# Graph network with relations and attention: the mask of self-edge messages moved to PSUM, the pick moved two tiles back

## The diff under test

The mask own_hot is copied once, after the first tile of layer 0, from SBUF to PSUM (own_mask, in ps_place, which the er products of layer 0 used before), and add_own_messages reads it there. The call for tile t-1 in tile t, after the first middle group or at the tile's end, becomes a call for tile t-2, between stage_this_tail and start_tile. The last two tiles are picked after the loop.

```diff
--- before.py
+++ after.py
@@ -261,6 +261,7 @@
         ps_place = ps("ps_place", [P, 512])
         mix = [ps_mix[:, 128 * i:128 * i + 128] for i in range(4)]
         ps_er = [ps_z[:, 0:H + D], ps_place[:, 0:H + D]]
+        own_mask = ps_place[:, 0:T * R].rearrange("p (t r) -> p t r", r=R)
         wgt = ps_cnt[:, 0:17 * H].rearrange("p (k h o) -> p k h o", h=H, o=1)
 
 
@@ -1474,8 +1475,8 @@
                     dve.wait_ge(s_rows, n_rows)
                     dve.reg_add(n_rows, n_rows, 1)
                     v.tensor_tensor(own_rows[:], rows[0][:, :, 0:D],
-                                    own_hot[:, bass.ds(t, 1), :].rearrange("p o (r f) -> p (o r) f", f=1
-                                                                           ).to_broadcast([P, R, D]), ALU.mult
+                                    own_mask[:, bass.ds(t, 1), :].rearrange("p o (r f) -> p (o r) f", f=1
+                                                                            ).to_broadcast([P, R, D]), ALU.mult
                                     ).then_inc(s_own_rows, 1)
                     dve.wait_ge(s_own, n_own)
                     dve.wait_ge(s_own_rows, n_masked)
@@ -1557,19 +1558,22 @@
             n_f = counter(dve, "v_fuse", (L - 1) * T + 1)
             n_T = counter(dve, "v_T", 1)
             n_last = counter(dve, "v_last_tile", 0)
+            n_picked = counter(dve, "v_picked", 0)
 
             def tile(l, t, first=False):
                 n, pairs, in_first = load_slots(dve, t)
                 in_tail = bits(dve, n, PAIR - 1)
                 stage_this_tail(t, in_tail, in_first)
+                if not first and l < L - 1:
+                    with dve.If(t > 1):
+                        add_own_messages(l, dve.snap(n_picked, min_val=0, max_val=T - 1))
+                        dve.reg_add(n_picked, n_picked, 1)
                 start_tile(l, t)
                 group("H", first=True, meanwhile=lambda: stage_next_head(t), own_gathered=l == 0)
                 if not first:
                     epilogue(l, dve.snap(n_last, min_val=0, max_val=T - 1))
                 with dve.If(in_first > 1):
                     group("M1")
-                    if not first:
-                        add_own_messages(l, dve.snap(n_last, min_val=0, max_val=T - 1))
                     with dve.If(in_first > 2):
                         group("M2")
                         with dve.If(in_first > 3):
@@ -1598,9 +1602,6 @@
                 if first:
                     merge_halves(l)
                 else:
-                    if l < L - 1:
-                        with dve.If(in_first < 2):
-                            add_own_messages(l, dve.snap(n_last, min_val=0, max_val=T - 1))
                     dve.reg_add(n_last, n_last, 1)
                 end_tile(t)
 
@@ -1612,10 +1613,16 @@
                     dve.wait_ge(s_er, 1)
                 both_halves_of_er()
                 dve.reg_mov(n_last, 0)
+                dve.reg_mov(n_picked, 0)
                 tile(l, 0, first=True)
+                if l == 0:
+                    dve.wait_ge(s_er, T)
+                    v.tensor_copy(own_mask, own_hot[:]).then_inc(s_own_type, 1)
+                    dve.wait_ge(s_own_type, 2)
                 with dve.Fori(1, T) as t:
                     tile(l, t)
                 epilogue(l, T - 1)
+                add_own_messages(l, T - 2)
                 add_own_messages(l, T - 1)
```

## The computation

```python
def _L0_gnn_ref(feat, src, dst, etype, temporal_weight, W_rel, b_rel, W_loop, W_gat, attn_l, attn_r, b_gat, W_fuse, b_fuse, W_gate, b_gate):
    N, E, D, R, H, L = (30000, 15000, 128, 16, 4, 3)
    ...
    for l in range(L):
        ht = jnp.einsum('nd,rdo->nro', h, W_rel[l])
        msg = ht[src, etype]
        h_rel = jax.ops.segment_sum(msg, dst, num_segments=n)
        h_rel = h_rel + h @ W_loop[l] + b_rel[l]
        z = (h @ W_gat[l]).reshape(n, H, DH)
        el = jnp.sum(z * attn_l[l], axis=-1)
        er = jnp.sum(z * attn_r[l], axis=-1)
        e = jax.nn.leaky_relu(el[src] + er[dst], 0.2)
        m = jax.ops.segment_max(e, dst, num_segments=n)
        ex = jnp.exp(e - m[dst])
        denom = jax.ops.segment_sum(ex, dst, num_segments=n)
        alpha = ex / denom[dst]
        h_gat = jax.ops.segment_sum(alpha[:, :, None] * z[src], dst, num_segments=n)
        h_gat = h_gat.reshape(n, D) + b_gat[l]
        hc = jnp.concatenate([h_rel, h_gat], axis=1) @ W_fuse + b_fuse
        ...
        h = jax.nn.relu(hc)
    return h
x = _layernorm(x + _L0_gnn_ref(x, src, dst, ...), axis=-1)
```

## Baseline

| | |
|---|---|
| median of 3 runs | 3562.57 us (3561.27 to 3563.65) |
| profiled execution, time | 3565.3 us |
| its span | 3563.6 us |
| VectorE busy | 2690.2 us (75%) |
| GpSimd busy | 2508.9 us (70%) |
| TensorE matmuls busy | 685.9 us (19%) |
| ScalarE busy | 431.6 us (12%) |
| chain that ended last | GpSimd 37%, issue 31%, VectorE 17%, DMA 7% |
| own_rows multiply, L1476 | 50 times, 2283 ns each |
| own_sum reduction, L1483 | 50 times, 3578 ns each |

### One profiled run, no edit

The page is one execution under the profiler, slowest core; times in us unless marked ns, Lnnn a source line. Parts: engine busy times, 40 slices in busy tenths (PEclk is TensorE's granted clock), DMA queues, the critical chain, the costliest instruction groups (busy, mean ns, idle before and its releaser), DMA issues.

```text
span 3563.6 us, 18787 instructions
## 1 busy us (share of the span) xinstructions
PE 685.9 (19%) x1897; PEld 369.1 (10%) x1897; DVE 2690.2 (75%) x3453; ACT 431.6 (12%) x813; POOL 2508.9 (70%) x2595
## 2 busy tenths in 40 slices
PE   8932111112222221111111111122000000000000
PEld 5421000001111110000000000011000000000000
DVE  7637877888777874787888877787577788877786
ACT  3530111111111111011111111111000000000000
POOL 1457777777777764777777777775677777777766
PEclk9975555555555555555555555555555555555555
DMA  7774444444444453444444444454344333333332
GB/s 272 311 238 128 133 142 150 149 147 147 142 143 145 142 160 102 127 143 132 149 149 148 148 139 137 143 160 142 106 107 107 106 106 107 106 107 107 105 99 78
DMA packets 140988, 499.73 MB, mean 140 GB/s; under 512 B 43525, under 2 KB 50250, under 8 KB 131362
## 3 DMA queue, kind: packets, MB, share of 16 engines
q0 software_dynamic: 127776, 438.20, 41.9%
q1 hardware_dynamic: 13186, 61.26, 4.5%
HBM read 334.80 MB, written 164.52 MB: 140 GB/s over the span
## 4 chain that ended last, share of the span: by engine, by line
POOL 37%; issue 31%; DVE 17%; DMA 7%; PE 4%; POOLq 2%; DVEq 1%; SPq 1%; ACT 1%; ACTq 0%
POOL meta_nat L614 16%; POOL late L614 13%; POOL scratch L614 6%; DVE own_sum L1483 3%; DVE acc L1439 3%; DMA late<-table,stage_mid 3%; DVE late L1435 2%; DMA meta_nat<-table,stage_head 2%; DVE own_rows L1476 2%; PE ps_table L918 1%; DVE meta_nat L1435 1%; DMA scratch<-table,stage_tail 1%; DVE scratch L1435 1%; PE ps_cnt L951 1%; POOLq L389 1%
## 5 line engine op out<-in xcount | busy, mean ns | idle before, releaser
L614 POOL DMA_INDIRECT meta_nat<-table,stage_head x1200 | 1195.0, 996 | 390.5 <-issue 368.3
L614 POOL DMA_INDIRECT late<-table,stage_mid x624 | 591.7, 948 | 190.1 <-issue 187.4
L614 POOL DMA_INDIRECT scratch<-table,stage_tail x579 | 547.8, 946 | 226.0 <-issue 223.8
L1057 PE MATMUL ps_mix<-ident,hr 128*128 128x128 f32 x75 | 35.6, 475 | 2162.3 <-DVE hg L1463 2162.3
L816 ACT ACTIVATE ps_cnt<-logit 128x68 f32<-128x68 f32 x183 | 42.3, 231 | 2824.7 <-DVE logit L1421 2824.7
L1439 DVE TENSOR_REDUCE acc<-meta_nat 128x132 f32<-128x2244 f32 x75 | 306.6, 4088 | 7.7
L1429 DVE TENSOR_REDUCE acc<-meta_nat 128x128 f32<-128x2048 f32 (+1 forms) x75 | 288.2, 3843 | 0.0
L1081 PE MATMUL ps_table<-wrel,hT 128*128 128x512 f32 x400 | 268.2, 833 | 0.0
L1057 PEld LDWEIGHTS ps_mix<-ident,hr 128*128 128x128 f32 x75 | 13.7, 182 | 2210.9 <-DVE hg L1463 2210.9
L1439 DVE TENSOR_REDUCE acc<-scratch 128x132 f32<-128x2112 f32 (+1 forms) x69 | 213.5, 3094 | 7.1
L1429 DVE TENSOR_REDUCE acc<-scratch 128x128 f32<-128x2048 f32 (+1 forms) x69 | 208.9, 3028 | 8.8
(11 more groups left out here) (261 smaller groups left out, 1920.2 us busy)
## 6 DMA issues: line engine op xcount, KB each, us to landing
table<-rows SPq DMA_DIRECT2D x25, 2080.0 KB, 7.1
meta_nat<-table,stage_head POOLq DMA_INDIRECT x1225, 2.8
late<-table,stage_mid POOLq DMA_INDIRECT x624, 2.8
scratch<-table,stage_tail POOLq DMA_INDIRECT x579, 2.8
meta<-meta_ranked SPq DMA_DIRECT2D x1, 2449.5 KB, 15.1
wrel<-in_L_gnn_W_rel POOLq DMA_DIRECT2D x2, 1024.0 KB, 13.3
meta_nat<-in_x SPq DMA_DIRECT2D x1, 832.0 KB, 19.6
table<-rows,stage_id POOLq DMA_INDIRECT x50, 7.8
```

The costliest lines, as they stand in the source:

```text
L614: pool.indirect_dma_start(out=slots[b][:, k, :], out_offset=None, in_=table[l % 2], in_offset=bass.IndirectOffsetOnAxis(ap=index, axis=0)) ...
L1057: pe.transpose(mix[0], hr[:], ident[:])
```

## Measured

The edit saved 2.9% of the run time.

The changed kernel took 3459.53 us (median of 4 runs, 3456.71 to 3462.93), the kernel before 3563.11 us beside it: a ratio of 0.9709, 95% interval 0.9692 to 0.9726, so 103.6 us less. The span of the profiled execution is 3461.3 us.

A forecast was written before the change was run, and what follows sets the result against it. GpSimd, issuing gathers without pause, bounds the two layers where the change acts. Held gathers -57, tail index waits -22, layer ends -8, branch and mask copy +2 sum to -85 us: 3478 us, range 3455 to 3512 us.

The forecast's parts named there:

- The held gathers: Beside VectorE's multiply of two SBUF inputs, gathers take 1.91 us instead of 0.95; the mask in PSUM gives -57 us.
- The waits for the tail's indices: Tiles without a middle group: GpSimd idles 2.62 us for indices behind the pick; picking after staging gives -22 us.
- The layer ends: Ends of layers: the closing chain loses one pick, about 4 us each, -8 us.
- The way to the other side: Tiles without middle group: 6.25 us before head group delays buffer and next indices, +144 us, near 3650 us; slower 0.03.
- the later head group: Head group, delayed by the pick now ahead of it: fits into VectorE's waits, no cost in the sum.
- The 2 us put down for one more branch and the copy of the mask: On VectorE: one branch more and copying the mask once, +2 us.

## Afterwards

### Why the prediction was right, and where its sizes were off

The prediction said 3478 us, in a range of 3455 to 3512 us; the kernel went from 3563.11 to 3459.53 us. The direction and both mechanisms held. The size was 103.6 us against 85 forecast: three terms were too small, one was put at nothing, and that the two main terms depend on each other was not seen.

**Main cause.** GpSimd bounds layers 0 and 1, in which the pick runs, and the change takes away both ways in which VectorE's pick of self-edge messages (multiply and sum) held it up. With both inputs in SBUF, the multiply held the gather that started beside it: 60.5 us over 46 gathers inside the loops, and 4.1 us over 3 stores at the layer ends. Where a tile has no middle group, GpSimd waited for the tail's indices, staged only behind the pick: 43.4 us in 20 waits. That they are waits for the indices shows in 19 of the 20: the gather starts 1.46 to 1.49 us after the cast that stages them, however early GpSimd was ready. After the change the two are 0 and 0.7 us. With only the mask in PSUM the kernel was 31 us faster, with only the move 35 us, with both 103.6 us: 38 us (within about 10 us, from the three intervals) come only from the two together.

**The held gathers: step right, size of the whole right, its worth alone not.** The prediction reckoned that a gather of 1.91 us beside the multiply would fall to 0.95 us, 57 us "nearly all on GpSimd's path". The head gathers fell from 996 to 949 ns and no gather over 1.2 us is left. With the mask put back into SBUF, in another buffer, and all else as in the changed kernel, gathers were held again, for 76.6 us, and 68 us of the gain were lost (the kernel took 0.9901 of the time before, not 0.9709). But in the kernel before, only about half of it was on the path. With the mask alone in PSUM, 29 us came back as longer waits for the tail's indices (43.4 to 72.4 us): in those tiles VectorE set the pace, and a faster GpSimd only came early. It is the move that makes these 29 us count, and the PSUM mask that keeps the move from making the holding worse (by 16.1 us). Less 6.1 us of further head waits, which appear only with both, these make 39 us, the 38 us that neither part gives alone.

The Trainium skill bears on this (SBUF — State Buffer, section "Who interferes with whom"): a VectorE instruction with two SBUF inputs contends with a GpSimd instruction that reads SBUF, and one with at most one such input, outside the 2-port perf modes, does not. The trace agrees: the 46 gathers held beside the multiply with two SBUF inputs took 1.89 to 3.08 us, and beside the same multiply with one input in PSUM they took 0.95 us. The same section reports that a tensor_tensor did not stall a DMA from GpSimd's queue; for these indirect gathers, whose indices lie in SBUF, the measurement says otherwise and decides.

**The waits for the tail's indices: mechanism right, term mis-sized.** The prediction saw 52 us of waits in the page, and counted only 22 us, putting the rest down to code fetch and the third layer. The third layer has 6.1 us of them, and 42.7 us went away; a pause that the staging does not explain was seen once in the first two layers, 2.20 us long. This is the step that was most off: nearly the whole sum was real and could have been split by layer in the trace.

**The layer ends: mis-sized.** Forecast were 8 us less, measured 14.4 us (104.6 to 90.2 us), 4.1 us of it from held instructions there. One pick of 6.2 us per layer no longer stands ahead of the last tile's rows, about 12 us in two layers. A part is taken back, because at the end of a layer ScalarE now waits for the first of two picks before it writes the last rows. The end of layer 0 in the changed kernel's timeline:

```profile
1310.62 0.15 DVE L1542 COPY stage_id<-id_u 128x1 int32<-128x1 int32 x1 [2.68 <-DMA table<-rows,stage_id]
1310.74 2.29 DVE L1477 TENSOR_TENSOR own_rows<-rows,ps_place 128x2048 f32<-128x2048 f32 x1
1313.14 1.94 ACT L847 ACTIVATE rows<-ps_z 128x2112 f32<-128x2112 f32 x1 [5.79 <-DVE own_rows L1477]
```

**The way to the other side: there, but small.** The prediction's sum took the later head group to cost nothing, as it fits into VectorE's waits; its rival was that 6.25 us ahead of that group would delay the head buffer in 23 tiles, +144 us. It does so mostly in the smallest tiles: waits for that buffer grew from 7.2 to 18.8 us, so 11.6 us were given back that the sum had at nothing. In the other tiles VectorE had waited for data. Doubling the multiply at the new place showed how much room is left: 117 us more of VectorE's time cost 27 us. The 2 us put down for one more branch and the copy of the mask are not seen by themselves; the copy took 0.57 us, once.

**The delay by two tiles is no gain of its own.** With the mask in PSUM and the pick two tiles later at its old place the kernel took 0.9931 of the time before (0.9905 to 0.9957), not less than with the mask in PSUM alone (0.9914, 0.9897 to 0.9930).

### What to carry to other kernels

Of two engines in a loop now one and now the other sets the pace, tile by tile; before pricing a stall, ask in each kind of tile whether the stalled engine waits a moment later anyway, since then the stall is worth nothing until that wait goes too. Work of VectorE that nobody waits for belongs directly behind the staging that somebody does wait for, even if it must then run on older data. Where both inputs of a VectorE instruction lie in SBUF and it runs beside GpSimd's gathers, a small and constant input is worth a place in PSUM.

### What the runs showed of the hardware that was not expected

A GpSimd gather or store that begins while VectorE multiplies two SBUF inputs ends a fixed 0.81 to 0.87 us after the multiply's end, so how long it is held depends on how soon after the multiply's start it began. In the kernel before, a gather that began 1.20 us behind the multiply's start was held for 0.96 us, one that began 0.02 us behind it for 2.13 us. Moving the multiply two tiles on and behind the staging, with the mask still in SBUF, raised the total inside the loops from 60.5 to 76.6 us.

A gather already under way is not held, even if it began only 0.03 us ahead of the multiply: it took 0.95 us. And the multiply is hardly slowed: 2.27 to 2.29 us in all 50 picks of the kernel before, 2.28 us in the median with the mask in PSUM. The one exception is in the kernel with the move alone, where a gather that began 0.03 us behind the multiply was not held, and the multiply took 2.35 us:

```profile
2167.57 2.35 DVE L1477 TENSOR_TENSOR own_rows<-rows,own_mask 128x2048 f32<-128x2048 f32 x1
2167.60 0.95 POOL L615 DMA_INDIRECT meta_nat<-table,stage_head  x1 [0.30 <-issue]
2168.85 1.89 POOL L615 DMA_INDIRECT meta_nat<-table,stage_head  x1 [0.30 <-issue]
```
